# Attention mask of a graph network: one quarter of each row tile made by GpSimd

## The chip, the cores and the metric

The kernel runs on one core of a Trainium2 chip. The metric is device time in microseconds (us) of one execution, lower is better. The engines have their own instruction queues and meet through semaphores: TensorE (PE, matmul), VectorE (DVE), ScalarE (ACT), GpSimd (POOL), and SyncE (SP), which here only issues DMAs.

## The reference

Four graph layers follow each other on x (4096 x 128, float32) with one dense 4096 x 4096 matrix adj, each added to its input and layer-normalised. The first three multiply adj or its transpose with the features. The fourth is two rounds of masked attention, and the change lies in it:

```
def _agnn(x, a, beta):
    x_norm = x / jnp.clip(jnp.linalg.norm(x, axis=-1, keepdims=True), EPS, None)
    scores = beta[0] * (x_norm @ x_norm.T)
    scores = jnp.where(a > 0, scores, NEG_INF)          # NEG_INF = -1e9
    attn = jax.nn.softmax(scores, axis=-1)
    return attn @ x
h = leaky(_agnn(x, a, beta1)); h = leaky(_agnn(h, a, beta2))
```

Here a is adj. So each score whose adj element is not above zero is pushed to -1e9 before the softmax over the row.

## The kernel before

The first 1424 us or so are the three other layers; the change does not touch them. What follows is the attention, twice (layer 0 and layer 1 in the code), each over 32 row tiles of 128 rows by 4096 columns. A tile's rows of adj are loaded by SyncE into one of four slots of `ring` (128 x 4096 float32 each), in four quarters of 1024 columns with a semaphore of their own (`a_loaded[slot][q]`). A slot's quarter is loaded again once TensorE has transposed the probabilities out of it (`tp_done`).

Per tile the work is this.
- The mask: VectorE turns a quarter of adj in place into 0 or -1e9 (`mask`, L836: is_le 0, then mult by -1e9).
- The query: GpSimd adds the high and low halves of the tile's normalised rows and scales them (`query`, L1213, L1216); ScalarE rounds the result to its high half (L1091), VectorE subtracts to get the low half (`query_low`, L840).
- The scores: TensorE makes 1024 columns at a time into two PSUM banks (L519); VectorE adds the masked quarter to them into `ring` and takes the row maximum at once (L908, the reduction), and after four quarters the maximum over all (L914).
- ScalarE takes the exponential in place, a quarter at a time (L1105).
- Two steps later TensorE transposes the probabilities in eight groups (L540) into two PSUM banks; ScalarE copies each group out as its high half (L1115), VectorE subtracts to get the low half (L921, "the subtraction").
- TensorE multiplies the transposed probabilities of two tiles with the values (L498, 12 matmuls a block, eight blocks for a pair of tiles).
- Once for each pair of tiles, in odd steps behind quarter 1, VectorE finishes the rows (`finish_rows`, L848 to L877: division, leaky relu, norm or moments); behind quarter 2 of the next even step it scales them (`finish_norm`). In layer 0 GpSimd stores h and, after a transposition by TensorE and a copy by ScalarE (L1127), `hk` (L1254), which is the next layer's key; it waits for each store to land before it goes on in its queue. In layer 1 it loads the residual rows and stores the output.

The order on every engine is written out by hand: `attention` calls each engine's `step(g, tt, ...)` for the tiles in turn, and a step works on the scores of its own tile, the masks and the query of the next, and the transposition of the tile two steps before. VectorE's step holds, for each quarter q: the reduction of quarter q, two subtractions, the mask of quarter q of the next tile, and behind quarter 1 `query_low` and the finishing. At the head of its step it waits until all masks of the tile are done, its own of the step before among them. GpSimd's step begins with the query of the next tile; behind it stand the stores. The only lines for VectorE's wait and GpSimd's query before the change:

```
ve.wait_ge(masked, g * 16 + 4 * (R0 + tt + 1))       # head of VectorE's step
query(*next_tile(g, tt))                             # head of GpSimd's step
```

Of the kernel before, what the change touches and what calls it, by code (L numbers as in the profile page):

```python
# [5 lines left out]
def build_gnn_stack(nc, x, adj, adj_t, w_in, w_out, alpha, w1t, b1, w2a, b2a, w2b, b2b, beta1, beta2, out):  # L6
    fp32 = mybir.dt.float32
    fp32r = mybir.dt.float32r
    ALU = mybir.AluOpType
# [5 lines left out]
    NT = N // P  # L15
    CH = 512
# [13 lines left out]
    NEG = -1e9  # L30
# [28 lines left out]
    with ctx:  # L59
# [3 lines left out]
        def sem(name):  # L63
            return ctx.enter_context(nc.semaphore(name))
# [53 lines left out]
        ring = sb("ring", [P, FR, N])  # L118
# [93 lines left out]
        s_masked = sem("s_masked")  # L212
        a_loaded = [[sem(f"a_loaded{i}_{q}") for q in range(4)] for i in range(FR)]
        masked = sem("masked")
        max_ready = sem("max_ready")
        exp_done = sem("exp_done")
        tp_done = sem("tp_done")
# [32 lines left out]
        def wait_apart(eng, semaphore, value):  # L250
            eng.wait_ge(semaphore, value)
            eng.sem_inc(carried, 1)
# [29 lines left out]
        def next_tile(g, tt):  # L282
            return (g, tt + 1) if tt < 3 else (g + 1, 0)
# [290 lines left out]
        def _(ve):  # L574
# [253 lines left out]
            for layer in range(2):  # L828
                R0 = NT * layer
                G0 = NT // 2 * layer  # L830

                def mask(g, tt, q):

                    ve.wait_ge(a_loaded[tt][q], g * 16 + 16 * (NT // 4 * layer + 1))
                    part = ring[:, tt, q * 2 * CH:(q + 1) * 2 * CH]
                    nc.vector.tensor_scalar(part, part, 0.0, NEG, ALU.is_le, ALU.mult).then_inc(masked, 1)  # L836
# [61 lines left out]
                def step(g, tt, scores, back, ends):  # L898
                    more = scores and not (isinstance(g, int) and g * 4 + tt == NT - 1)
                    if scores:  # L900
                        ve.wait_ge(masked, g * 16 + 4 * (R0 + tt + 1))
                    for q in range(4):
                        if scores:

                            wait_apart(ve, s_ready, g * 16 + (4 * (R0 + tt) + q + 1))
                            b = 2 * (q % 2)
                            part = ring[:, tt, q * 2 * CH:(q + 1) * 2 * CH]
                            nc.vector.tensor_tensor_reduce(  # L908
                                out=part, in0=psum[:, b:b + 2, :].rearrange("p b c -> p (b c)"), in1=part,
                                scale=1.0, scalar=-3e38, op0=ALU.add, op1=ALU.max,  # L910
                                accum_out=mx[:, tt % 2, q:q + 1]).then_inc(s_masked, 1)
                        if scores and q == 3:
                            ve.wait_ge(s_masked, g * 16 + (4 * (R0 + tt) + 6))
                            nc.vector.tensor_reduce(out=nmx[:, tt:tt + 1], in_=mx[:, tt % 2, :], axis=AX.X,  # L914
                                                    op=ALU.max, negate=True).then_inc(max_ready, 1)
                        if back:

                            for w in (2 * q, 2 * q + 1):
                                ve.wait_ge(ev_high, g * 32 + (8 * (R0 + tt - 2) + w + 1))
                                cut = pt_cut(w, tt)  # L920
                                nc.vector.tensor_tensor(pt_l[cut], psum[:, 4 + w % 2, :].rearrange(  # L921
                                    "p (u i) -> p u i", i=P), pt_h[cut].bitcast(fp32), ALU.subtract)\
                                  .then_inc(ev_low, 1)
                        if more:
                            mask(*next_tile(g, tt), q)
                            if q == 1:
                                query_low(*next_tile(g, tt))
                        if ends and tt % 2 and q == 1:
                            finish_rows(g, tt)
                        if q == 2 and normed(g, tt, ends) is not None:  # L930
                            finish_norm(normed(g, tt, ends))
                for q in range(4):
                    mask(0, 0, q)

                for part in range(4):
# [210 lines left out]
        def _(pool):  # L1146
# [57 lines left out]
            for layer in range(2):  # L1204
                R0 = NT * layer

                def query(g, tt):

                    if not (layer == 0 and isinstance(g, int) and g * 4 + tt == 0):

                        pool.wait_ge(ql_ready, g * 4 + (R0 + tt))
                    cut = bass.ds(g * (4 * P) + tt * P, P)
                    nc.gpsimd.tensor_tensor(q_f[:, 0, :], k_h[:, cut].bitcast(fp32), k_l[:, cut].bitcast(fp32),  # L1213
                                            ALU.add).then_inc(q_raw, 1)
                    wait_apart(pool, q_raw, g * 4 + (R0 + tt + 1))
                    nc.gpsimd.tensor_scalar(q_f[:, 1, :], q_f[:, 0, :], sc[:, 1 + layer:2 + layer], None, ALU.mult)\  # L1216
                      .then_inc(q_made, 1)

                def values_low(part):
                    pool.wait_ge(v_high, part + 1)  # L1220
                    half = slice(part * (NT // 2), (part + 1) * (NT // 2))
                    nc.gpsimd.tensor_tensor(v_l[:, half, :], xn[:, half, :], v_h[:, half, :].bitcast(fp32),
                                            ALU.subtract).then_inc(v_split, 1)

                def x3_rows(G):
                    return bass.ds(G * PT2, PT2)

                def step(g, tt, scores, back, ends):
                    G = g * 2 + (tt // 2 - 2)
                    if scores and not (isinstance(g, int) and g * 4 + tt == NT - 1):  # L1230
                        query(*next_tile(g, tt))
                    if layer == 1 and isinstance(g, int) and g == 0 and tt < 2:
                        values_low(tt)
                    if ends and tt % 2 and layer == 0:
                        wait_apart(pool, hs_ready, G + 1)
                        pool.dma_start(h_d[x3_rows(G), :].rearrange("(t p) d -> p t d", p=P), hy[:, :, :])\
                          .then_inc(h_stored, 16)
                        pool.wait_ge(hss_ready, G + 1)
                        nc.gpsimd.tensor_tensor(rn[:, 0:2], ss[:, 0:2], mhalf[:, 0:2], ALU.pow).then_inc(hrn_ready, 1)
                        pool.wait_ge(h_stored, G * 16 + 16)  # L1240
                        pool.sem_inc(hy_free, 1)
                    if ends and tt % 2 and layer == 1:
                        pool.wait_ge(var_ready, G + (LN_CHUNKS + 1))
                        nc.gpsimd.tensor_tensor(rstd[:, 0:2], var_s[:, 0:2], mhalf[:, 0:2], ALU.pow)\
                          .then_inc(rstd_ready, 1)
                        if not (isinstance(g, int) and g * 2 + tt // 2 - 2 == NT // 2 - 1):

                            wait_apart(pool, rstd_ready, G + (LN_CHUNKS + 1))
                            pool.dma_start(x3_s[:, :, :], x3_d[x3_rows(G + 1), :].rearrange("(t p) d -> p t d", p=P))\
                              .then_inc(x3_loaded, 16)  # L1250
                    G = normed(g, tt, ends)
                    if G is not None and layer == 0:
                        wait_apart(pool, hk_ready, G + 2)
                        pool.dma_start(hk_d[:, x3_rows(G)], hk[:, :]).then_inc(hk_stored, 16)  # L1254
                        pool.wait_ge(hk_stored, G * 16 + 16)
                        pool.sem_inc(hk_free, 1)
                    if G is not None and layer == 1:
                        wait_apart(pool, out_ready, G + 1)
                        pool.dma_start(out[x3_rows(G), :].rearrange("(t p) d -> p t d", p=P), hz[:, :, :])\
                          .then_inc(out_done, 16)  # L1260
                        pool.wait_ge(out_done, G * 16 + 16)
                        pool.sem_inc(out_free, 1)


                pool.wait_ge(k_split, 4 * layer + 1)
                if layer == 1:
                    pool.sem_inc(out_free, 1)
                    pool.wait_ge(x_stored, 16 * len(STORE_PASSES) * NCH)
                    pool.dma_start(x3_s[:, :, :], x3_d[0:PT2, :].rearrange("(t p) d -> p t d", p=P))\
                      .then_inc(x3_loaded, 16)  # L1270
                query(0, 0)
                attention(pool, step)
            pool.wait_ge(out_done, 16 * (NT // 2))
    return nc
# [30 lines left out]
```

## Time and profile before

| what | value |
|---|---|
| median of 3 runs | 2497.74 us (2497.14 to 2500.86) |
| the profiled execution | 2502.37 us, its span 2500.7 us |
| TensorE busy | 2366.2 us, 95% |
| VectorE busy | 2097.4 us, 84% |
| ScalarE busy | 1571.3 us, 63% |
| GpSimd busy | 335.4 us, 13% |

The span runs from the first to the last instruction of one execution taken by the profiler; the execution's own time has some 1.7 us around it. Busy times are unions of the instructions' times. TensorE's ends are modelled, so a busy TensorE isn't TensorE at its peak. In the timeline a row's number in square brackets is the time that its engine stood idle just before, with what ended the wait.

### The profile page before, as it was taken

What the parts mean: (1) busy time and instruction counts of PE and PEld (TensorE: products, weight loads), DVE (VectorE), ACT (ScalarE), POOL (GpSimd) and SP (SyncE); (2) the same over time, 40 slices, a digit from 0 to 9 for tenths busy, and PEclk for the clock granted to TensorE, in tenths of its full rate; (3) what the DMA queues carried; (4) which work ended last, traced back from release to release, by engine and by line L of the source; (5) the groups of instructions that cost most, each with busy time, mean ns of one, the idle gap of its engine ahead of it and who ended that gap; (6) DMA issues with size and microseconds to landing.
All of it is one profiled execution on the core that took longest, in us unless ns stands there. A gap on an engine that the chain in (4) does not pass through costs nothing. (4 is left out here: it accounts for less than half of the span.)

```text
span 2500.7 us, 35849 instructions
## 1 busy us (share of the span) xinstructions
PE 2366.2 (95%) x12704; PEld 1941.9 (78%) x12704; DVE 2097.4 (84%) x2829; ACT 1571.3 (63%) x1839; POOL 335.4 (13%) x322
## 2 busy tenths in 40 slices
PE   8999899999999999999999699999999599999997
PEld 3454788777788888888888579888888488888886
DVE  6575899999988888888898788888887689999995
ACT  5565677666677767677677465665665365555554
POOL 0000010335200000000043311111111301111111
PEclk9999999999999999999999899999999799999999
DMA  9867699999999989999999634444443444444440
GB/s 378 306 248 289 261 353 354 349 352 355 362 379 380 363 332 342 343 376 382 363 343 345 254 111 150 138 142 143 142 143 104 161 137 144 143 143 143 143 126 14
DMA packets 111507, 627.32 MB, mean 251 GB/s; under 512 B 12832, under 2 KB 15392, under 8 KB 54048
## 3 DMA queue, kind: packets, MB, share of 16 engines
q1 hardware_dynamic: 104304, 610.31, 67.4%
q0 software_dynamic: 4992, 14.69, 1.7%
q8 instruction: 72, 1.18, 0.2%
q10 hardware_dynamic: 2096, 0.79, 0.1%
q14 instruction: 43, 0.35, 0.1%
HBM read 615.25 MB, written 10.49 MB: 250 GB/s over the span
## 5 line engine op out<-in xcount | busy, mean ns | idle before, releaser
L583 DVE TENSOR_TENSOR low_ring<-raw_ring,high_ring 128x2048 fp32r<-128x2048 f32 x384 | 874.5, 2290 | 123.7 <-ACT high_ring L993 119.5
L993 ACT ACTIVATE high_ring<-raw_ring 128x2048 fp32r<-128x2048 f32 x384 | 735.4, 1916 | 258.2 <-PE psum L433 249.0
L431 PE MATMUL psum<-high_ring,xs 128*128 128x512 f32 x1536 | 609.4, 397 | 20.1 <-DVE low_ring L583 20.1
L433 PE MATMUL psum<-high_ring,xs 128*128 128x512 f32 x1536 | 600.4, 391 | 0.0
L432 PE MATMUL psum<-low_ring,xs 128*128 128x512 f32 x1536 | 600.3, 391 | 0.0
L1115 ACT ACTIVATE pt_h<-psum 128x512 fp32r<-128x512 f32 x512 | 295.2, 597 | 350.2 <-PE psum L540 341.6
L498 PE MATMUL psum<-pt_h,xs 128*128 128x256 f32 x2048 | 423.2, 290 | 5.4 <-DVE pt_l L921 4.9
L921 DVE TENSOR_TENSOR pt_l<-psum,pt_h 128x512 fp32r<-128x512 f32 x512 | 341.6, 688 | 97.4 <-ACT pt_h L1115 95.2
L431 PEld LDWEIGHTS psum<-high_ring,xs 128*128 128x128 f32 x1536 | 289.4, 188 | 88.8 <-DVE low_ring L583 21.0
L498 PEld LDWEIGHTS psum<-pt_h,xs 128*128 128x128 f32 x2048 | 334.5, 190 | 21.2 <-DVE pt_l L921 17.5
L433 PEld LDWEIGHTS psum<-high_ring,xs 128*128 128x128 f32 x1536 | 289.1, 188 | 61.1
L519 PE MATMUL psum<-xs,q_h 128*128 128x512 f32 x1024 | 305.4, 421 | 32.3 <-DVE q_l L840 22.2
L432 PEld LDWEIGHTS psum<-low_ring,xs 128*128 128x128 f32 x1536 | 289.5, 188 | 56.3
L908 DVE CUSTOM_DVE_ANT_0 ring<-psum,ring 128x1024 f32<-128x1024 f32 x256 | 312.6, 1221 | 18.9 <-DVE ring L836 15.8
L540 PE MATMUL psum<-ident,ring 128*128 128x128 f32 x2048 | 294.1, 274 | 32.9 <-DVE pt_l L921 32.7
L1105 ACT ACTIVATE ring<-ring,nmx 128x1024 f32<-128x1024 f32 x256 | 294.8, 1152 | 23.4 <-DVE nmx L914 23.4
L498 PE MATMUL psum<-pt_l,xs 128*128 128x256 f32 x1024 | 289.2, 282 | 0.0
L540 PEld LDWEIGHTS psum<-ident,ring 128*128 128x128 f32 x2048 | 236.4, 140 | 64.9 <-DVE pt_l L921 43.0
L390 PE MATMUL psum<-ring,xt 128*128 128x512 f32 x512 | 222.5, 597 | 12.3 <-DMA ring<-in_adj_dram 12.3
L1188 POOL TENSOR_TENSOR rstd<-var_s,mhalf 128x4 f32<-128x4 f32 x24 | 70.7, 2947 | 1214.0 <-DVE var_s L672 1214.0
L519 PEld LDWEIGHTS psum<-xs,q_h 128*128 128x128 f32 x1024 | 177.9, 194 | 60.2 <-DVE q_l L840 23.0
L390 PEld LDWEIGHTS psum<-ring,xt 128*128 128x128 f32 x512 | 98.1, 192 | 135.2 <-issue 122.1
(128 smaller groups left out, 2021.9 us busy)
## 6 DMA issues: line engine op xcount, KB each, us to landing
raw_ring<-in_adj_t_dram SPq DMA_DIRECT2D x384, 1024.0 KB, 5.1
ring<-in_adj_dram SPq DMA_DIRECT2D x256, 512.0 KB, 3.6
ring<-in_adj_dram SPq DMA_DIRECT2D x32, 2048.0 KB, 8.5
x_d<-ys POOLq DMA_DIRECT2D x16, 256.0 KB, 5.9
xr<-x_d POOLq DMA_DIRECT2D x8, 256.0 KB, 7.1
h_d<-hy POOLq DMA_DIRECT2D x16, 128.0 KB, 2.6
hk_d<-hk POOLq DMA_DIRECT2D x16, 128.0 KB, 3.4
xt<-hk_d SPq DMA_DIRECT2D x4, 512.0 KB, 5.7
```

Of the source, the lines that this page charges most:

```text
L390: last = nc.tensor.matmul(psum[:, c, :], x0[:, n * OT + t, :], tile[:, t, c * CH:(c + 1) * CH], start=(n + t == 0), stop=(n == NO - 1 and ...
L431: nc.tensor.matmul(o, x_high, high[:, j, :], start=(u == 0), stop=False)
L432: nc.tensor.matmul(o, x_high, low[:, j, :], start=False, stop=False)
L433: last = nc.tensor.matmul(o, x_low, high[:, j, :], start=False, stop=(u == NT - 1))
L498: last = nc.tensor.matmul(psum[:, 6, 0:PT2], v[:, u, :], probs[:, u, :], start=(u == 0 and v is v_h and probs is pt_h), stop=(u == NT - 1 ...
L519: last = nc.tensor.matmul(psum[:, 2 * (q % 2) + c, :], weights[:, slot, :], part[:, j:j + CH], start=(weights is q_h and part is k_h), sto ...
L540: last = nc.tensor.transpose(psum[:, 4 + w % 2, i * P:(i + 1) * P], ring[:, (tt - 2) % 4, u * P:(u + 1) * P], ident[:, :])
L583: nc.vector.tensor_tensor(flat(low_tile(T)), raw_tile(T), flat(high_tile(T)).bitcast(fp32), ALU.subtract).then_inc(low_made, 1)
L908: nc.vector.tensor_tensor_reduce(out=part, in0=psum[:, b:b + 2, :].rearrange("p b c -> p (b c)"), in1=part, scale=1.0, scalar=-3e38, op0=A ...
L921: nc.vector.tensor_tensor(pt_l[cut], psum[:, 4 + w % 2, :].rearrange("p (u i) -> p u i", i=P), pt_h[cut].bitcast(fp32), ALU.subtract)\
L993: nc.scalar.activation(flat(high_tile(T)), raw_tile(T), ACT.Copy).then_inc(high_made, 1)
L1115: nc.scalar.activation(pt_h[pt_cut(w, tt)], psum[:, 4 + w % 2, :].rearrange("p (u i) -> p u i", i=P), ACT.Copy).then_inc(ev_high, 1)
```

## The change

The mask of the last quarter (q = 3) of each row tile is no longer made by VectorE but by GpSimd, right behind the query of the same tile, with a semaphore of its own, `masked_last`. VectorE makes the other three and waits for GpSimd's just before its reduction of quarter 3. The operation and its operands are the same.

```
-                        ve.wait_ge(masked, g * 16 + 4 * (R0 + tt + 1))
+                        ve.wait_ge(masked, g * 12 + 3 * (R0 + tt + 1))
                     for q in range(4):
                         if scores:
                             wait_apart(ve, s_ready, g * 16 + (4 * (R0 + tt) + q + 1))
+                            if q == 3:
+                                wait_apart(ve, masked_last, g * 4 + (R0 + tt + 1))
...
                         if more:
-                            mask(*next_tile(g, tt), q)
+                            if q < 3:
+                                mask(*next_tile(g, tt), q)
...
-                for q in range(4):
+                for q in range(3):
                     mask(0, 0, q)
...
+                def mask_last(g, tt):
+                    wait_apart(pool, a_loaded[tt][3], g * 16 + 16 * (NT // 4 * layer + 1))
+                    part = ring[:, tt, 6 * CH:8 * CH]
+                    nc.gpsimd.tensor_scalar(part, part, 0.0, NEG, ALU.is_le, ALU.mult).then_inc(masked_last, 1)
...
                         query(*next_tile(g, tt))
+                        mask_last(*next_tile(g, tt))
...
                 query(0, 0)
+                mask_last(0, 0)
                 attention(pool, step)
```

## Rows read from the trace of the kernel before

**Rows 1.** Stage from 1450 us: its length, busy us by engine, granted clock, DMA.
```profile
1450.00:2500.70 1050.70, 971.33 (x6703) 873.79 (x6701) 889.19 (x1783) 606.25 (x1131) 149.54 (x218) 0.98 0.43 132
```

**Rows 2.** Waits, 1460:2500: who <- for whom: total us, times, longest.
```profile
POOL q_f L1213 <- DMA hk_d<-hk: 39.6, 12, 4.2
...
PE psum L540 <- DVE pt_l L921: 31.8, 41, 1.4
...
DVE ring L908 <- DVE ring L836: 15.3, 60, 0.3
...
POOL q_f L1216 <- POOL q_f L1213: 13.1, 59, 0.5
```

**Rows 3.** Chain of waits, a pair in layer 0: start us, us, what.
```profile
1718.12 0.61 POOL q_f L1216
...
1720.79 0.68 DVE ring L836
...
1725.77 0.66 PE psum L540 x4
```

**Rows 4.** Chain of waits, a pair in layer 1.
```profile
2098.15 0.70 DVE ring L836
...
2105.00 0.68 DVE ring L836
```

**Rows 5.** Timeline, layer 1, odd step: start us, us, engine, line, operation [idle].
```profile
2096.93 1.31 DVE L921 TENSOR_TENSOR pt_l<-psum,pt_h 128x512 fp32r<-128x512 f32 x2
...
2101.46 0.68 DVE L836 TENSOR_SCALAR ring<-ring 128x1024 f32<-128x1024 f32 x1
...
2103.79 1.29 DVE L921 TENSOR_TENSOR pt_l<-psum,pt_h 128x512 fp32r<-128x512 f32 x2 [0.51 <-ACT pt_h L1115]
...
2101.00 0.39 PE L498 MATMUL psum<-pt_h,xs 128*128 128x256 f32 x1 [0.24 <-DVE pt_l L921]
...
2097.12 0.33 SPq L349 DMA_DIRECT2D ring<-in_adj_dram  x1
```

**Rows 6.** Line L1216, GpSimd: ns minimum/median/maximum.
```profile
L1216 POOL TENSOR_SCALAR q_f<-q_f,sc x64: 601/605/2662, 1431.7 to 2425.3; 128x128 f32<-128x128 f32 x64
```

**Rows 7.** Table by line, GpSimd's memsets: busy us, mean ns.
```profile
L1149 POOL MEMSET ident<- 128x128 f32 x1 | 0.2, 204 | 0.0
L1148 POOL MEMSET mhalf<- 128x4 f32 x1 | 0.1, 101 | 0.0
```

**Rows 8.** Timeline, start of layer 1, VectorE and GpSimd.
```profile
1975.93 2.71 DVE L840 TENSOR_TENSOR q_l<-q_f,q_h 128x128 fp32r<-128x128 f32 x1 [3.17 <-ACT q_h L1091]
...
1980.45 1.21 DVE L908 CUSTOM_DVE_ANT_0 ring<-psum,ring 128x1024 f32<-128x1024 f32 x1
...
1981.78 3.74 DVE L836 TENSOR_SCALAR ring<-ring 128x1024 f32<-128x1024 f32 x1
...
1973.98 4.51 POOL L1222 TENSOR_TENSOR xs<-t1t,xs 128x2048 fp32r<-128x2048 f32 x1 [4.97 <-ACT xs L1141]
...
1979.95 5.01 POOL L1222 TENSOR_TENSOR xs<-t1t,xs 128x2048 fp32r<-128x2048 f32 x1
```

**Rows 9.** Timeline, layer 0, even step: load, mask, subtraction, transposes.
```profile
1728.54 0.33 SPq L349 DMA_DIRECT2D ring<-in_adj_dram  x1
...
1733.28 0.69 DVE L836 TENSOR_SCALAR ring<-ring 128x1024 f32<-128x1024 f32 x1
...
1735.02 0.69 DVE L921 TENSOR_TENSOR pt_l<-psum,pt_h 128x512 fp32r<-128x512 f32 x1
...
1736.93 0.60 PE L540 MATMUL psum<-ident,ring 128*128 128x128 f32 x4
```

**Rows 10.** DMA issues, 2090:2480: KB each, median us to landing.
```profile
ring<-in_adj_dram SPq DMA_DIRECT2D x87, 512.0 KB, 3.6
```

**Rows 11.** Timeline, start of layer 0, GpSimd's first query and VectorE's q_l.
```profile
1431.70 0.61 POOL L1216 TENSOR_SCALAR q_f<-q_f,sc 128x128 f32<-128x128 f32 x1 [0.22 <-POOL q_f L1213]
...
1432.69 0.29 DVE L840 TENSOR_TENSOR q_l<-q_f,q_h 128x128 fp32r<-128x128 f32 x1 [1.52 <-ACT q_h L1091]
```

More of the change, by code:

```diff
@@ L214, in build_gnn_stack @@
         masked = sem("masked")
+        masked_last = sem("masked_last")
         max_ready = sem("max_ready")
```

## The prediction

> **What bounds the kernel now.** I read the busy times by stage first. From 1450 us on, which is the attention, TensorE is busy 971.33 of 1050.70 us and VectorE 889.19, while GpSimd works 149.54 us [rows 1]. TensorE is the bound, VectorE is close behind, and GpSimd has room. The table of waits then says how often VectorE holds TensorE up: the transposes of L540 waited 31.8 us in 41 waits for the low halves that VectorE makes at L921 [rows 2]. That is the most that a lighter VectorE could give back in the steady part, about 1.3%.
>
> The chain of waits shows which of the four masks lie on the path. Steps come in pairs, an even and an odd one. In layer 0 the odd step hangs on a store: hk goes to DRAM, GpSimd then makes the next query (ends 1718.73), ScalarE and VectorE follow, VectorE's mask of quarter 1 stands on the chain at 1720.79, then the finishing of two row tiles, and at 1725.77 TensorE is let go [rows 3]; from there to the next store it runs through. The mask of quarter 3 is not on that chain. In layer 1 it is: the chain passes the mask of quarter 3 at 2098.15 and that of quarter 1 at 2105.00 [rows 4].
>
> **The change, removed work.** VectorE loses 64 masks of about 0.69 us (32 row tiles in each of two layers, durations from [rows 3, 4]), 44 us in all, and at the head of each step the wait for that mask, 15.3 us in 60 waits, 0.26 us each [rows 2]. Some 59 us leave VectorE, but only what TensorE waited for counts.
> - Layer 1, odd steps: TensorE stood 0.24 us before 2101.00 for the subtraction that follows this mask [rows 5]. That wait goes; its scores, which end then, are late next. 14 such pairs: -3.4 us.
> - Layer 0: nothing. After even steps the store and the query end last; after odd steps TensorE runs without a stop from 1725.77.
>
> **Added work: how long GpSimd's mask takes.** No row has it: a tensor_scalar of 128x1024 with two operations. GpSimd's tensor_scalar of 128x128 takes 605 ns at the median [rows 6]; eight of it are 4.8 us, the upper end. Its cheapest stream, the memset, takes 204 ns for 128 columns and 101 for 4 [rows 7], 0.83 ns a column, so 0.95 us for 1024, the lower end. The long instruction of this engine, an addition over 128x2048, takes 4.51 us [rows 8], half of it 2.25; with some overhead I take 2.35 us, since this row is the nearest in length.
>
> The Trainium skill ("GPSIMD Engine Reference", section 4.1) says that GpSimd is about twice slower than VectorE on two inputs, but roughly at line rate on one, as here. The 2.25 above comes from a two-input row; by the rule the mask would be near the lower end, and the sum that of the second rival. No run here shows which.
>
> **Added work: who is held up.** In layer 1's first microseconds GpSimd adds over 128x2048 twice. VectorE's q_l subtraction (two SBUF inputs) begun meanwhile took 2.71 us and ended 0.15 us after GpSimd's instruction; its mask begun at 1981.78 took 3.74 us and ended 0.56 us after GpSimd's at 1984.96; the reduction from PSUM at 1980.45 kept its 1.21 us [rows 8]. So a mask of VectorE that begins under GpSimd's waits for its end, and three masks a step are still VectorE's. I place each in time. GpSimd starts 0.22 us after what it waited for (13.1 us in 59 waits, [rows 2]).
> - Layer 0, odd steps. GpSimd's mask follows its late query: 1718.73 + 0.22 + 2.35 = 1721.30. VectorE's mask of quarter 1 begins at 1720.79 [rows 3], so it is caught and ends at 1721.86 in place of 1721.47: 0.39 us, on the chain to 1725.77. The store behind made 12 queries late [rows 2]: +4.7 us.
> - Even steps, both layers. GpSimd waits for the load of the last quarter: issued at 1728.54 [rows 9], landed 3.6 us later [rows 10], so it works from 1732.36 to 1734.71. VectorE's mask of quarter 0 begins at 1733.28 and would end at 1735.27, 1.30 late. The subtraction of 1735.02 then ends at 1737.01, and TensorE's transposes that need its bank begin at 1736.93 [rows 9]: 0.1 us, in 27 steps +2.7 us. The rest is hidden by VectorE's idle time.
> - Layer 1, odd steps: the load issued at 2097.12 has landed at 2100.72, GpSimd could start at 2100.94. VectorE's mask of quarter 0 stood at 2101.46; without the mask at 2098.15 it follows the subtractions that end at 2098.24 and comes 0.8 us sooner, at 2100.7 [rows 4, 5, 10]. VectorE is first by 0.2 us; GpSimd then works from 2101.4 to 2103.8 and is out of the way of the next mask at 2105.00. Cost nothing, with little margin: the first rival.
> - Start of each layer: the mask of tile 0 stands right behind the query that ends at 1432.31, runs to 1434.88, and VectorE's q_l of 1432.69 to 1432.98 [rows 11] ends at 1435.03. TensorE's first scores wait for q_l: 2.0 us, twice, +4.1 us.
> - The first three steps of each layer have no or few products, and VectorE sets their pace. Each saves up to 0.95 us, and one of its masks is caught: between -0.95 and +1.3 us a step (2.35 + 0.56 - 0.68 - 0.95), I take +0.5, so +3.0 us over six.
> - GpSimd's own queue: in layer 0's odd steps the mask stands ahead of the store of h and of the next query, but that store waits for VectorE's finishing, which VectorE's program has behind the mask of quarter 1, and the hk store comes a step later: no cost. VectorE's extra wait before quarter 3 is met long before: nothing.
>
> Sum: 4.7 + 2.7 - 3.4 + 4.1 + 3.0 = +11.1 us. The profiled execution took 2502.37 us, so 2513.5. The median shown is 2497.74, 4.6 below that execution, so 2509 by the median's measure.
>
> **The rivals.**
> 1. GpSimd wins the race in layer 1's odd steps. It works from 2100.94 to 2103.29, VectorE's mask of quarter 0 ends at 2103.85 in place of 2102.15. Of these 1.70 us, 0.51 were idle before the subtraction at 2103.79 [rows 5]; 1.19 us go on to TensorE, and the 0.24 isn't won. 14 x 1.43 = 20 us more: 2529. For it: a margin of 0.2 us. Against: that VectorE's mask is ready first by the rows.
> 2. The other side, faster: GpSimd's mask is short, 0.95 to 1.7 us, the pace of the memset. It decides below about 2.0 us: then quarter 1 of layer 0 and quarter 0 of the even steps aren't delayed. At 1.2 us the start costs 2 x 0.85 = 1.7, the first steps give back about 0.7 each (-4), layer 1 gives -3.4: -6 us, 2492. For it: the memset. Against: every arithmetic row of GpSimd is slower than its memset.
> 3. GpSimd's mask is as slow as its short tensor_scalar, 4.8 us. Layer 0 odd +2.8 x 12 = 34; even steps +2.5 x 27 = 68; layer 1 odd: GpSimd until 2106.4, the mask of quarter 1 +1.3 x 14 = 18; starts and first steps +25: about 2643.
> 4. VectorE's load is the bound after all, and its queue passes the relief on: up to the 31.8 us of [rows 2], 2466 to 2490. Against: the chain has the removed mask in one layer alone.
>
> **How the numbers follow.** Forecast, mask of 1.9 to 2.9 us and VectorE first in layer 1: chance 0.40, its own range 2498 to 2530 (at 2.9 us the odd and even terms are 11 and 17). Rival 1: 0.20. Rival 2: 0.22. Rival 3: 0.10. Rival 4: 0.08. I leave out rivals 3 and 4's far part and the slow end of 1: range 2488 to 2535. A measurement of this kernel tells about 0.2%, 5 us, from no change. Faster by more: rival 4 and two thirds of rival 2, 0.22. Within: the short end of the forecast and the rest of rival 2, 0.18. Slower: 0.60.
>
> **What would show it.** GpSimd's mask in the table by line: 64 instructions near 2.35 us. VectorE's masks, 192: in layer 0's odd steps that of quarter 1 takes about 1.1 us, in even steps that of quarter 0 about 2.0, in layer 1's odd steps that of quarter 0 stays at 0.69. TensorE's wait before 2101.00 is gone, its wait for L921 in odd steps of layer 0 is longer by 0.4. The prediction is wrong if GpSimd's mask lies outside 1.9 to 2.9 us, if VectorE's masks keep 0.69 us under GpSimd's, or if TensorE's waits shrink by more than 10 us.

## The result: 0.15% faster, and the profile after

The changed kernel takes 2496.22 us at the median of 20 runs (2492.98 to 2497.51); the kernel before took 2498.43 us in the 20 runs beside it. The ratio is 0.9985, with a 95% interval of 0.9978 to 0.9991: 2 to 5 us faster, where 11 us slower was forecast. The forecast itself counted less than 5 us (0.2%) as no change.

The profiled execution took 2494.44 us. The busy times on the page:

```profile
PE 2358.0 (95%) x12704; PEld 1942.7 (78%) x12704; DVE 2069.5 (83%) x2765; ACT 1572.1 (63%) x1839; POOL 572.7 (23%) x386
```

The attention's stage in the view by stage (length; busy us of PE, weight load, DVE, ACT, POOL; clock; DMA):

```profile
1450.00:2492.80 1042.80, 963.39 (x6702) 875.82 (x6701) 860.59 (x1721) 606.78 (x1131) 377.61 (x279) 0.98 0.43 133
```

VectorE lost 28.6 us of work in this stage and GpSimd gained 228 [rows 1]. TensorE stood idle for 79.4 us of the stage in both kernels; its busy time fell by 7.9 us, which is all that the stage lost. Since the ends of its matmuls are modelled, a wait shows partly as idle time and partly as a longer matmul, as e1_nobody shows below.

The table by line has GpSimd's new masks and the three masks left to VectorE (count; busy us, mean ns; idle before):

```profile
L1227 POOL TENSOR_SCALAR ring<-ring 128x1024 f32<-128x1024 f32 x64 | 239.5, 3741 | 161.0 <-DMA ring<-in_adj_dram 160.9
...
L837 DVE TENSOR_SCALAR ring<-ring 128x1024 f32<-128x1024 f32 x192 | 147.6, 771 | 2.7 <-ACT xt L1048 2.7
```

GpSimd's mask takes 3.74 us on average, 3.64 at the median, five times VectorE's. VectorE's masks have risen from 0.71 to 0.77 us on average, so they are held now and then, but seldom. The table of waits (total us, times, longest) against [rows 2]; the first line is from the kernel before, the others from the changed one:

```profile
PE psum L498 <- DVE pt_l L921: 4.9, 18, 0.7
...
POOL ring L1227 <- DMA ring<-in_adj_dram: 160.9, 44, 9.0
...
POOL q_f L1217 <- DMA hk_d<-hk: 36.3, 12, 4.2
PE psum L541 <- DVE pt_l L924: 36.0, 42, 1.4
...
ACT q_h L1095 <- POOL q_f L1220: 33.1, 13, 4.2
...
PE psum L499 <- DVE pt_l L924: 0.2, 1, 0.2
```

TensorE waits for VectorE's subtractions at two places. Before its transposes (L541, before L540) it is 36.0 us where it was 31.8; before its products (L499, before L498) it is 0.2 us where it was 4.9. The sum is the same: one wait went, the other grew. The hk stores held the query 36.3 us in place of 39.6: these landings differ from execution to execution, and 3 of the 8 us between the two profiled executions are theirs, not the change's.

**Where VectorE's masks meet GpSimd's.** Layer 0, an odd step and the even one behind it, in the timeline (start, length, engine, line; idle in brackets; `...` stands for rows left out, and VectorE's rows and TensorE's stand behind GpSimd's):

```profile
1714.86 0.61 POOL L1220 TENSOR_SCALAR q_f<-q_f,sc 128x128 f32<-128x128 f32 x1 [0.22 <-POOL q_f L1217]
1715.45 3.67 POOL L1227 TENSOR_SCALAR ring<-ring 128x1024 f32<-128x1024 f32 x1
...
1728.99 3.64 POOL L1227 TENSOR_SCALAR ring<-ring 128x1024 f32<-128x1024 f32 x1 [3.62 <-DMA ring<-in_adj_dram]
...
1717.54 0.68 DVE L837 TENSOR_SCALAR ring<-ring 128x1024 f32<-128x1024 f32 x1
1718.14 0.28 DVE L841 TENSOR_TENSOR q_l<-q_f,q_h 128x128 fp32r<-128x128 f32 x1
...
1730.02 0.68 DVE L837 TENSOR_SCALAR ring<-ring 128x1024 f32<-128x1024 f32 x1
...
1722.53 0.66 PE L541 MATMUL psum<-ident,ring 128*128 128x128 f32 x4 [0.85 <-DVE pt_l L924]
```

The mask of quarter 1 at 1717.54 begins 2.09 us into GpSimd's mask and keeps its 0.68 us; so does q_l behind it, which has two SBUF inputs; so does the mask of quarter 0 at 1730.02, 1.03 us into GpSimd's next. The forecast held both masks to GpSimd's end. Layer 1's odd steps are another matter:

```profile
2282.18 0.68 DVE L837 TENSOR_SCALAR ring<-ring 128x1024 f32<-128x1024 f32 x1
2285.87 1.05 DVE L837 TENSOR_SCALAR ring<-ring 128x1024 f32<-128x1024 f32 x1
...
2282.26 4.12 POOL L1227 TENSOR_SCALAR ring<-ring 128x1024 f32<-128x1024 f32 x1 [0.47 <-DMA ring<-in_adj_dram]
...
2292.13 0.66 PE L541 MATMUL psum<-ident,ring 128*128 128x128 f32 x4 [1.22 <-DVE pt_l L924]
...
2095.42 3.64 POOL L1227 TENSOR_SCALAR ring<-ring 128x1024 f32<-128x1024 f32 x1 [0.30 <-DMA ring<-in_adj_dram]
...
2095.47 1.53 DVE L837 TENSOR_SCALAR ring<-ring 128x1024 f32<-128x1024 f32 x1
```

Here VectorE's mask of quarter 0 begins 0.08 us ahead of GpSimd's, and GpSimd's takes 4.12 us in place of 3.64. VectorE's mask of quarter 1 then begins 0.51 us before GpSimd's end (2286.38) and takes 1.05 us. Where GpSimd came first, at 2095.42, VectorE's mask of quarter 0 took 1.53 us and ended 1.58 us behind GpSimd's start, long before its end. And at layer 0's start q_l began under GpSimd's first mask and lost 0.6 us, not 2 (the last row is from the kernel before, whose query and q_l stand in [rows 11]):

```profile
1431.16 0.62 POOL L1220 TENSOR_SCALAR q_f<-q_f,sc 128x128 f32<-128x128 f32 x1 [0.22 <-POOL q_f L1217]
1431.85 3.65 POOL L1227 TENSOR_SCALAR ring<-ring 128x1024 f32<-128x1024 f32 x1
...
1432.15 0.89 DVE L841 TENSOR_TENSOR q_l<-q_f,q_h 128x128 fp32r<-128x128 f32 x1 [1.52 <-ACT q_h L1095]
...
1436.21 1.23 DVE L911 CUSTOM_DVE_ANT_0 ring<-psum,ring 128x1024 f32<-128x1024 f32 x1 [0.76 <-issue]
...
1436.16 1.23 DVE L908 CUSTOM_DVE_ANT_0 ring<-psum,ring 128x1024 f32<-128x1024 f32 x1 [0.16 <-issue]
```

Counted from the end of the query, the first reduction comes 4.43 us later where it was 3.85, so the 0.6 us are lost in full; at layer 1's start, in the same way, 0.5 us are.

So GpSimd's one-input instruction holds VectorE in a stretch at its start, up to 1.02 us (1.58 less the 0.56 us that a released mask still needs, [rows 8]), and in one at its end, and lets it through in between.

### The profile page after: what moved, and what is told of

It is laid out like the page before. It is cut to its first block and busy times, and to the rows that moved or that the text cites. A ratio compares the mean times of both kernels' runs of the same rounds, so it can differ in the third digit from the quotient of the medians.

```text
span 2492.8 us, 36047 instructions
## 1 busy us (share of the span) xinstructions
PE 2358.0 (95%) x12704; PEld 1942.7 (78%) x12704; DVE 2069.5 (83%) x2765; ACT 1572.1 (63%) x1839; POOL 572.7 (23%) x386
## 5 line engine op out<-in xcount | busy, mean ns | idle before, releaser
L499 PE MATMUL psum<-pt_h,xs 128*128 128x256 f32 x2048 | 420.1, 289 | 0.2 <-DVE pt_l L924 0.2
L499 PEld LDWEIGHTS psum<-pt_h,xs 128*128 128x128 f32 x2048 | 334.4, 190 | 4.5 <-DVE pt_l L924 0.4
L541 PE MATMUL psum<-ident,ring 128*128 128x128 f32 x2048 | 293.8, 274 | 36.7 <-DVE pt_l L924 36.5
L911 DVE CUSTOM_DVE_ANT_0 ring<-psum,ring 128x1024 f32<-128x1024 f32 x256 | 312.3, 1220 | 18.8 <-PE psum L520 14.5
L541 PEld LDWEIGHTS psum<-ident,ring 128*128 128x128 f32 x2048 | 236.3, 140 | 68.5 <-DVE pt_l L924 46.6
L499 PE MATMUL psum<-pt_l,xs 128*128 128x256 f32 x1024 | 288.9, 282 | 0.0
L1227 POOL TENSOR_SCALAR ring<-ring 128x1024 f32<-128x1024 f32 x64 | 239.5, 3741 | 161.0 <-DMA ring<-in_adj_dram 160.9
```

Of the source, the lines that this page charges most:

```text
L499: last = nc.tensor.matmul(psum[:, 6, 0:PT2], v[:, u, :], probs[:, u, :], start=(u == 0 and v is v_h and probs is pt_h), stop=(u == NT - 1 ...
L541: last = nc.tensor.transpose(psum[:, 4 + w % 2, i * P:(i + 1) * P], ring[:, (tt - 2) % 4, u * P:(u + 1) * P], ident[:, :])
L911: nc.vector.tensor_tensor_reduce(out=part, in0=psum[:, b:b + 2, :].rearrange("p b c -> p (b c)"), in1=part, scale=1.0, scalar=-3e38, op0=A ...
```

## Experiments

The experiments set two theories against each other. **A:** the removed mask lies on TensorE's path only in the first steps of each layer and in layer 1's odd steps, so it is worth about 10 us; GpSimd's instruction takes a part back where one of its two holds meets a VectorE mask on the path. **B:** the removed work was worth much more, and GpSimd took that back. Where a run has rivals of its own, they stand with it.

The stages below are worked out from one profiled execution of each kernel (the one of the kernel before took 2502.37 us, 4 more than its median), as the time from one tile's first reduction (L908, in other kernels the same statement a few lines lower) to another's, in us:

| kernel | layer 0, tile 0 to 6 | layer 0, 6 to 31 | layer 1, 0 to 6 | layer 1, 6 to 31 |
|---|---|---|---|---|
| before | 74.0 | 393.7 | 84.4 | 390.5 |
| changed | 72.1 | 390.2 | 83.3 | 388.3 |
| e1_nobody | 70.7 | 390.5 | 79.5 | 384.5 |
| e2_extra | 75.0 | 390.9 | 85.6 | 390.3 |
| e3_quarter1 | 73.1 | 384.2 | 84.8 | 383.4 |
| e4_late1 | 74.2 | 382.9 | 83.5 | 382.8 |
| e5b_one_op_timed | 71.2 | 395.5 | 82.3 | 384.7 |
| e6_two_in | 71.1 | 390.7 | 80.1 | 386.3 |
| e8_both | 74.2 | 392.1 | 86.2 | 381.9 |
| e9_late1_pool3 | 72.0 | 383.2 | 83.8 | 376.9 |
| e10_order | 73.9 | 383.0 | 85.8 | 382.5 |
| e11_late1_nobody | 71.4 | 381.1 | 79.3 | 376.7 |

### e1_nobody: the removed work alone

```
-        nc.gpsimd.tensor_scalar(part, part, 0.0, NEG, ALU.is_le, ALU.mult).then_inc(masked_last, 1)   # and its calls
...
-        wait_apart(ve, masked_last, g * 4 + (R0 + tt + 1))
+        wait_apart(ve, a_loaded[tt][3], g * 16 + 16 * (NT // 4 * layer + 1))
```

> The changed kernel without GpSimd's mask: quarter 3 of each tile is masked by nobody (so its scores stay unmasked), VectorE waits for the load of that quarter instead. It shows what the removed work is worth alone. Theory A (the removed mask lies on the path only in the first steps and in layer 1's odd steps): 6 to 12 us faster than before, that is at most some 8 us better than the changed kernel. Rival B (the removed work is worth much more and GpSimd's mask takes it back by holding VectorE up): 20 us faster than before or more.

Measured: 2487.06 us, ratio 0.9954 (0.9941 to 0.9968), 11 us faster. Theory A holds and B falls. By stages the gain is 3.3 and 4.9 us in the first steps and 6.0 in the rest of layer 1. In layer 0's rest it shows 3.2, and the stores landed 3.4 us sooner (the query waited 36.2 us for them, 39.6 before); e2_extra, where VectorE makes all four masks, has 390.9 us there with 36.7 us of such waits, so those 3.2 us are not the mask's. Of layer 1's two waits of TensorE in a pair the first is gone and the second stands, the same 0.86 us (timeline of TensorE; the first three rows are from the kernel before, the other three from e1_nobody):

```profile
2100.13 0.63 PE L519 MATMUL psum<-xs,q_l 128*128 128x512 f32 x2
2101.23 0.28 PE L498 MATMUL psum<-pt_l,xs 128*128 128x256 f32 x1
2110.91 0.66 PE L540 MATMUL psum<-ident,ring 128*128 128x128 f32 x4 [0.86 <-DVE pt_l L921]
...
2119.30 0.63 PE L519 MATMUL psum<-xs,q_l 128*128 128x512 f32 x2
2119.88 0.28 PE L498 MATMUL psum<-pt_l,xs 128*128 128x256 f32 x1
2129.58 0.66 PE L540 MATMUL psum<-ident,ring 128*128 128x128 f32 x4 [0.86 <-DVE pt_l L923]
```

From the last score matmuls to the second product it was 1.10 us (2100.13 to 2101.23) and is 0.58 (2119.30 to 2119.88). The wait that went was thus worth 0.52 us a pair, and not the 0.24 us that the row at 2101.00 [rows 5] shows as idle time.

In the changed kernel the second wait is 1.22 us in most pairs: the mask of quarter 1 that took 1.05 us.

### e2_extra: the added work alone

```
+        spare = sb("spare", [P, 2 * CH])
...
+                def mask_spare(g, tt):
+                    wait_apart(pool, a_loaded[tt][3], g * 16 + 16 * (NT // 4 * layer + 1))
+                    wait_apart(pool, spare_done, g * 4 + (1 * (R0 + tt) + 1))
+                    nc.gpsimd.tensor_scalar(spare[:, :], spare[:, :], 0.0, NEG, ALU.is_le, ALU.mult).then_inc(spare_done, 1)
```

> The kernel before (VectorE makes all four masks) with GpSimd doing the same instruction on a spare tile of the same size, at the same place of its queue and behind the same load. It shows what the added work costs alone. Theory A (VectorE's masks are held only when they begin in the first 1.0 us or in the last 0.9 us of GpSimd's 3.64 us): 2 to 8 us slower than before; masks of VectorE that begin 1.0 to 2.1 us behind GpSimd's start keep 0.69 us. Rival B (GpSimd's instruction costs what the removed work gave): 15 us slower or more.

Measured: 2502.27 us, ratio 1.0014 (1.0005 to 1.0023), 4 us slower. Theory A holds: the 18 masks that began 1.1 to 2.1 us behind GpSimd's start kept 0.68 us. Removed and added work alone give -11 and +4, so -7; both together gave -4 by the ratio. The intervals leave little more than that open, and the stages say where the two meet: in the rest of layer 1 the added work alone costs nothing (390.3 against 390.5), but 3.8 us with quarter 3's mask gone (388.3 against 384.5). In e2_extra GpSimd comes ahead of VectorE there and is done before the mask of quarter 1 begins; without quarter 3's mask VectorE comes first. So 14 of VectorE's masks ran into the end of GpSimd's in the changed kernel, 3 in e2_extra.

### e3_quarter1: another quarter for GpSimd

```
-                            if q == 3:
+                            if q == 1:
                                 wait_apart(ve, masked_last, g * 4 + (R0 + tt + 1))
...
-                            if q < 3:
+                            if q != 1:
                                 mask(*next_tile(g, tt), q)
...
-                    part = ring[:, tt, 6 * CH:8 * CH]
+                    part = ring[:, tt, 2 * CH:4 * CH]
```

> GpSimd masks quarter 1 in place of quarter 3, everything else as in the changed kernel. VectorE's mask of quarter 1 stands on the chain in the odd steps of both layers, 0.69 us in 27 pairs. Theory A (which mask leaves VectorE decides): 12 to 18 us faster than before, 10 or more better than the changed kernel. Rival C (VectorE's queue only moves its wait to another place): within 4 us of the changed kernel, 2494 to 2500.

Measured: 2485.25 us, ratio 0.9941 (0.9928 to 0.9955), 15 us faster by the ratio, 11 more than the changed kernel with the same amount of work moved. Theory A holds and C falls. The gain lies in the rest of both layers (9.5 us, 2 of it the stores', and 7.1), where the mask of quarter 1 stood on the chain [rows 3, 4].

### e4_late1: the same mask, only later, on VectorE

```
                         if more:
-                            mask(*next_tile(g, tt), q)
+                            if q == 1 and tt % 2:
+                                pass
+                            else:
+                                mask(*next_tile(g, tt), q)
+                            if q == 3 and tt % 2:
+                                mask(*next_tile(g, tt), 1)
```

> The kernel before, no mask on GpSimd; in odd steps VectorE makes the mask of quarter 1 at the end of the step, behind that of quarter 3, instead of ahead of the finishing of the rows. No work is removed. Theory A (the place of this mask in VectorE's order is what TensorE waits for): 12 to 20 us faster than before. Rival C (VectorE is simply full, so its order does not matter): within 4 us of the kernel before; rival D (the late mask now delays the head of the next step): slower by 5 us or more.

Measured: 2483.16 us, ratio 0.9939 (0.9926 to 0.9953), 15 us faster with no work removed and GpSimd untouched: as much as from moving this mask to GpSimd (e3_quarter1). Theory A holds; C and D fall. In layer 1 TensorE's wait behind the finishing fell from 0.86 to 0.27 us, the one ahead of quarter 1's product stayed at 0.24 or 0.25 (it needs quarter 3's mask gone):

```profile
2118.98 0.38 PE L498 MATMUL psum<-pt_h,xs 128*128 128x256 f32 x1 [0.25 <-DVE pt_l L921]
2128.30 0.66 PE L540 MATMUL psum<-ident,ring 128*128 128x128 f32 x4 [0.27 <-DVE pt_l L921]
```

### e5_one_op and e5b_one_op_timed: one operation in place of two

```
-        nc.gpsimd.tensor_scalar(part, part, 0.0, NEG, ALU.is_le, ALU.mult).then_inc(masked_last, 1)
+        nc.gpsimd.tensor_scalar(part, part, 0.0, None, ALU.is_le).then_inc(masked_last, 1)
```

> The changed kernel with one operation in GpSimd's instruction: the comparison alone, without the multiplication by -1e9 (so quarter 3 of each tile gets 0 or 1 added and is not masked). Theory R (the instruction reads its 1024 columns in its first 1.0 us, works, and writes them in its last 0.9 us; only these two stretches hold VectorE): well under 3.64 us, and VectorE's masks are still held in the first 1.0 us and again at the end. Theory P (each of the two operations is a pass of its own over the columns, of 1.0 us each, and the port is free between them): about half, 1.8 us, with one held stretch and none at the end.

A single run took 2503.01 us, which settles no time. The same kernel in eleven runs:

> The kernel of e5_one_op (GpSimd's comparison alone, quarter 3 not masked), now timed against the kernel before. In the one look GpSimd's instruction was 2.77 us in place of 3.64 and held VectorE in its first 1.02 us and from about 1.9 us on; in layer 0's odd steps VectorE's mask of quarter 1, 2.1 us behind its start, now fell into the second stretch (0.55 us each). Theory A (what decides is where the two stretches fall, not how long the instruction is): no faster than the changed kernel in spite of the shorter instruction, 0 to 6 us slower than it. Rival G (the one look was an outlier; a shorter instruction is a faster kernel): 2 to 6 us faster than the changed kernel, as with the two-input one.

Measured: 2496.02 us, ratio 0.9995 (0.9986 to 1.0004), not faster than the changed kernel (0.9985) although GpSimd's instruction is shorter. So theory A holds and rival G falls. GpSimd's line (ns minimum/median/maximum):

```profile
L1227 POOL TENSOR_SCALAR ring<-ring x64: 2764/2772/3322, 1433.3 to 2424.1; 128x1024 f32<-128x1024 f32 x64
```

An odd step of layer 0 in the timeline:

```profile
1718.35 2.77 POOL L1227 TENSOR_SCALAR ring<-ring 128x1024 f32<-128x1024 f32 x1
...
1720.43 1.24 DVE L837 TENSOR_SCALAR ring<-ring 128x1024 f32<-128x1024 f32 x1
...
1725.96 0.65 PE L541 MATMUL psum<-ident,ring 128*128 128x128 f32 x4 [1.78 <-DVE pt_l L924]
```

One operation less is 0.87 us less. VectorE's mask of quarter 1, 2.08 us into GpSimd's instruction as before, is now held to its end (1721.12) plus 0.55. In the stages layer 0 loses 5.3 us against the changed kernel and layer 1 gains 3.6: there the same mask now begins behind GpSimd's end, and TensorE's wait of 1.22 us is back at 0.86 in most pairs. Of the two theories on the instruction R holds and P falls: it is shorter by 0.87 us, not by half, and both holds, at the start and at the end, are still there. With 0.87 us for each operation, 1.0 for the first hold and 0.9 for the last the two-operation instruction comes to 3.6 us. That these two holds are its reading and its writing fits, but no run separates them.

### e6_two_in: two inputs

```
+        nc.gpsimd.tensor_tensor(part, part, part, ALU.subtract).then_inc(masked_last, 1)   # in place of the tensor_scalar
```

> The changed kernel with a GpSimd instruction of two SBUF inputs in place of the mask: the quarter minus itself, 128x1024 (so quarter 3 is not masked). By the addition over 128x2048 before, about 2.3 us. Theory R (an instruction with two inputs reads and writes all the time): a mask of VectorE that begins 1.0 us behind its start takes 1.9 us in place of 0.69, in nearly every even step, and the run is 2 to 8 us slower than the changed kernel. Rival (VectorE gets through a longer GpSimd instruction of either kind): masks keep 0.69 us at that offset and the time is that of the changed kernel or less, since the instruction is shorter.

Measured: 2490.41 us, ratio 0.9963 (0.9953 to 0.9974), 9 us faster than before, so faster than the changed kernel. Even steps in the timeline:

```profile
2110.63 1.90 POOL L1227 TENSOR_TENSOR ring<-ring 128x1024 f32<-128x1024 f32 x1 [4.16 <-DMA ring<-in_adj_dram]
...
2141.52 1.90 POOL L1227 TENSOR_TENSOR ring<-ring 128x1024 f32<-128x1024 f32 x1 [4.59 <-DMA ring<-in_adj_dram]
...
2111.67 1.41 DVE L837 TENSOR_SCALAR ring<-ring 128x1024 f32<-128x1024 f32 x1
...
2142.52 1.45 DVE L837 TENSOR_SCALAR ring<-ring 128x1024 f32<-128x1024 f32 x1
```

Here theory R holds for the mechanism: a mask that begins 1.0 us behind the start, which went free under the one-input instruction, waits for the end of this one plus 0.55. The expected loss in time does not come, so the rival was right on the time: in even steps the delay is hidden (the rest of layer 0 takes 390.7 us, 390.5 in e1_nobody), and the instruction, 1.90 us and not 2.3, is over before quarter 1's mask begins in the odd steps.

The Trainium skill ("SBUF — State Buffer", section "SBUF: two separate sides") says that VectorE in its two-port mode, or with two SBUF inputs, and GpSimd share one port pair as an exclusive lock, held for the whole instruction. The two-input rows agree, here and in [rows 8]; under the one-input instruction VectorE was let through from 1.02 to some 2.7 us of 3.64, and for such an instruction the measurement decides.

### e7_extra3: three of GpSimd's instructions in each step

```
+                    nc.gpsimd.tensor_scalar(spare[:, :], spare[:, :], 0.0, NEG, ALU.is_le, ALU.mult).then_inc(spare_done, 1)   # three times
```

> The kernel before with three of GpSimd's instructions on a spare tile in each step, one behind the other, 11 us of a step of 15.7. VectorE's four masks now begin at every offset from GpSimd's start. Theory A (held in the first 1.0 us and the last 0.9 us, free between): about half of the masks keep 0.69 us, none takes over 1.8, and the run is 10 to 30 us slower than before, partly because the next query waits behind three masks in GpSimd's queue. Rival (a hold of the whole instruction, 3.64 us): masks of up to 4.2 us, mean over 1.8, 60 us slower or more.

Measured: 2580.43 us, ratio 1.0324 (1.0309 to 1.034), 81 us slower. The size is the one that the rival expected, but not for its reason: masks of VectorE that began 1.0 to 2.55 us behind GpSimd's start kept 0.69 us, none took over 1.6, and their mean is 0.80, so the holds are as theory A has them. The time went into GpSimd's queue, where the next query stands behind three masks (table of waits, up to 2500 us):

```profile
ACT q_h L1093 <- POOL q_f L1220: 107.1, 38, 10.7
...
PE psum L542 <- DVE pt_l L923: 68.9, 42, 8.7
```

ScalarE waits 107 us for the query, 33 in the changed kernel, and single waits of TensorE reach 8.7 us.

### e8_both: quarters 1 and 3 on GpSimd

```
+                    for q in (1, 3):
+                        wait_apart(pool, a_loaded[tt][q], g * 16 + 16 * (NT // 4 * layer + 1))
+                        part = ring[:, tt, q * 2 * CH:(q + 1) * 2 * CH]
+                        nc.gpsimd.tensor_scalar(part, part, 0.0, NEG, ALU.is_le, ALU.mult).then_inc(masked_last, 1)
```

> GpSimd masks quarters 1 and 3, VectorE 0 and 2. By the runs so far: quarter 1 alone on GpSimd gave 13 us, quarter 3 some 3. Theory A (the mask of quarter 1 in odd steps and that of quarter 3 in layer 1 both stand on the path, and GpSimd has room for 7.3 us a step): 15 to 20 us faster than before. Rival (GpSimd's queue becomes the bound: stores and the next query stand behind two masks): 8 us faster or less, with TensorE or ScalarE waiting for q_f longer than 33 us in all.

Measured: 2495.21 us, ratio 0.9984 (0.9975 to 0.9993), 4 us faster: theory A's sum of the two gains fails and the rival holds.

```profile
ACT q_h L1095 <- POOL q_f L1220: 41.1, 15, 6.0
...
PE psum L541 <- DVE pt_l L924: 35.7, 38, 5.1
```

The query comes later again (41.1 us, 6.0 at the longest); layer 0's rest is 7.9 us longer than with quarter 1 alone, both first stages as slow as before or slower. Only layer 1's rest gains.

### e9_late1_pool3, e10_order and e11_late1_nobody: the two places together

```
-                            if q < 3:
+                            if q in (((0, 1, 2), (0, 2))[tt % 2]):
                                 mask(*next_tile(g, tt), q)
+                            if q == 3 and tt % 2:
+                                mask(*next_tile(g, tt), 1)
```

> The changed kernel (GpSimd masks quarter 3) with VectorE's mask of quarter 1 at the end of odd steps, behind the work of quarter 3. Two gains in one: the late mask alone gave 15 us, GpSimd's mask alone 3. Theory A (they take different waits of TensorE away: the late mask the one after the finishing, GpSimd's the one before quarter 1's product in layer 1, 0.25 us in 14 pairs, and half a microsecond of each layer's first steps; and no mask of VectorE begins in GpSimd's last 0.9 us any more): 17 to 24 us faster than the kernel before. Rival E (with the late mask the rest of VectorE's load is off the path, so GpSimd's mask only adds its holds): 10 to 15 us, no better than the late mask alone.

Measured: 2476.5 us, ratio 0.9905 (0.989 to 0.992), 24 us faster than the kernel before: the best version that computes everything. Theory A holds and E falls. TensorE's wait for the subtractions before its transposes is halved (36.0 in the changed kernel), and the one before its products stays gone (0.2 us; 4.9 in e4_late1):

```profile
PE psum L541 <- DVE pt_l L924: 17.8, 36, 1.4
```

So with the mask of quarter 1 out of the way GpSimd's help is worth more than alone: 15 us without it (e4_late1), 24 with it. Part of that may be that two of VectorE's masks ran into the end of GpSimd's here, 14 in the changed kernel.

VectorE alone, by order only (from the kernel before):

```
+                            for part in (((0,), (1,), (2, 3), ()), ((0,), (), (2,), (3, 1)))[tt % 2][q]:
+                                mask(*next_tile(g, tt), part)
```

> VectorE makes all four masks, GpSimd none; only the order changes: in odd steps quarter 1's mask goes to the end, in even steps quarter 3's goes ahead, behind quarter 2's, so that neither stands where TensorE waits. Theory A (place decides, not amount): 17 to 22 us faster than the kernel before, as much as with GpSimd's help. Rival F (the early mask delays the reduction and the subtractions of quarter 3 in even steps): 12 us faster or less.

Measured: 2484.16 us, ratio 0.9934 (0.9921 to 0.9948), 16 us. It lies between the two expectations and can't be told from e4_late1: moving quarter 3's mask ahead in even steps gave nothing that can be measured. Its trace shows what stands against it. TensorE's wait before its products is gone (0.2 us, 4.9 in e4_late1), but the early mask stands ahead of `finish_norm` in VectorE's queue, so the store of the output goes out later. GpSimd's next query waited 46.3 us in all for these stores (23.2 in e4_late1), ScalarE waited 54.5 us for the query (33.8), and TensorE 20.6 us before its transposes (15.3). That this took the gain back fits, but no run separates it.

The version of e9 without GpSimd's mask (the edit of e9_late1_pool3 and that of e1_nobody together):

> The kernel of e9_late1_pool3 without GpSimd's mask: VectorE's mask of quarter 1 late in odd steps, quarter 3 masked by nobody (its scores stay unmasked). It shows what GpSimd's instruction still costs in that version. Theory A (with the mask of quarter 1 out of the way, nothing on the path is held by GpSimd any more in the steady part; the first steps alone are): 3 to 6 us faster than that version, 26 to 30 us faster than the kernel before. Rival (the holds still cost in the steady part): 10 us or more faster than that version.

Measured: 2468.51 us, ratio 0.9884 (0.9869 to 0.9899), 29 us faster than before and 5 more than e9_late1_pool3. Theory A holds: the difference lies in the first steps (0.6 and 4.5 us). In the rest of layer 0 it is 2.1 us, where the stores landed 2.6 us sooner; layer 1's rest is 376.7 against 376.9. In that version GpSimd's mask is free in the steady part of layer 1.

## Why the prediction was wrong, step by step

The step that failed is who is held up: the forecast let GpSimd's mask hold VectorE for its whole length, and the mask holds it only at its start and at its end. With that, GpSimd's duration and the worth of the removed mask were mis-sized. By stages the forecast had +4.1 us for the two starts, +3.0 for the first steps and 4.7 + 2.7 - 3.4 = +4.0 for the rest; the profiled executions show +1.1, -3.0 and -2.4, the stores' landings left out. That the time lies within the stated 2488 to 2535 us is luck, as two of these errors went opposite ways.

- **GpSimd's duration** was 2.35 us in the forecast and is 3.64. The row nearest in length was one of another kind, with two inputs and one operation; by e6_two_in that kind takes 1.90 us here. The upper end, 4.8 us from eight short tensor_scalars, did hold it. The lower end, 0.95 us from the memset, was far off. The Trainium skill ("GPSIMD Engine Reference", section 4.1) has one-input work at roughly line rate, which the prediction put near that end. The trace does not agree: with two operations the instruction takes five times as long as VectorE's mask (0.69 us), with one (2.77 us) four times.
- **Who is held up** is the step that turned the sign. The forecast took the hold of the two-input rows [rows 8] for GpSimd's mask too. Its terms +4.7 (layer 0, odd), +2.7 (even steps) and +4.1 us (start) rest on that. The first two are zero: those masks began 2.09 and about 1.0 us behind GpSimd's start, between the holds, and kept 0.69 us. At the starts q_l lost 0.6 and 0.5 us, and the first reductions came that much later: +1.1 us. The two errors, on the duration and on the hold, went opposite ways: with 3.64 us and a hold of the whole instruction the same terms would be 1.68 x 12 = 20 and 1.4 x 27 = 38 us.
- **The first steps**: +0.5 us a step forecast; the stages, of six steps each, show 1.9 and 1.1 us less. Removed alone they give 3.3 and 4.9 (e1_nobody), so GpSimd's masks took back 1.4 and 3.8.
- **Layer 1, odd steps, removed work**: 3.4 us forecast, 6.0 by e1_nobody. The mechanism was right, as the wait of 0.24 us is gone; the size was not. The forecast took the idle time in the row for the whole wait, and TensorE's starts moved together by 0.52 us, with which the 6.0 us in 12.5 pairs, 0.48 each, agree.
- **Layer 1, odd steps, the race**: VectorE's mask of quarter 0 was let through first in 11 of the 13 pairs behind the first steps, as forecast, with 0.16 us to spare at most. That GpSimd is then "out of the way of the next mask at 2105.00" was wrong, since it takes 3.64 us, and 4.0 to 4.2 when it comes second: that mask was held to 1.05 us, on the path. It gave back 3.8 of the 6.0 us (388.3 against 384.5).
- **Layer 0: nothing to gain** from quarter 3's mask was right: e1_nobody's 3.2 us there come with the stores' landings, and are the same without any mask removed (e2_extra).
- **GpSimd's queue and VectorE's extra wait**: no cost, as forecast; ScalarE's wait for the query did not grow (33.1 us, 36.8 before). It does with a second mask (e8_both).
- Of the rivals none came out. Two had the sign. The second rests on a mask of 0.95 to 1.7 us, and it takes 3.64. The fourth has the relief of VectorE passed on by its queue, but e1_nobody limits what VectorE's relief could bring to 11 us.

By the medians, then, the removed work was worth -11 us, of which GpSimd's instruction took some 8 back; the forecast had -3.4 and +14.5.

## What to carry to other kernels

Ask of every operation where it stands in its engine's order against the wait of the bounding engine, before asking which engine should do it: quarter 1's mask moved to another place of the same queue gave 15 us, as much as handing it to GpSimd, and quarter 3's mask moved to GpSimd 4. Before an operation is moved to GpSimd, take its duration from a row of the same kind of instruction, with as many inputs and operations, and ask which of VectorE's instructions begin in its holds; the count of its busy time alone tells neither. And a second operation on the same helper can take back most of what the first brings, as its queue also carries work that others wait for: both masks on GpSimd brought 4 us, quarter 1's alone 15.

## What the runs showed of the hardware

- A GpSimd tensor_scalar of 128x1024 float32 took 3.64 us with two operations and 2.77 with one; a subtraction of two inputs 1.90 us.
- VectorE's mask (SBUF to SBUF, 0.69 us for 1024 columns) and its q_l with two SBUF inputs waited for the end of a two-input GpSimd instruction whenever they began under it. Under the one-input instruction they waited only until 1.02 us behind its start (the mask then ends 1.58 us behind that start), and the mask again in its last 0.9 us, where q_l was not held (begun 0.5 us before that end it kept 0.28 us, e9_late1_pool3). Reductions and subtractions from PSUM were never held.
- The hold goes both ways: where VectorE's mask began just ahead, GpSimd's took 4.0 to 4.2 us.
